# Layer 0 of a graph kernel: two low parts ahead of a read of sums, three rounded rows ahead of the rounded sums

### What is the reference?

```python
def L0(x, src, dst, eps, W1, b1, g1, be1, W2, b2, g2, be2):
    agg = segment_sum(x[src], dst)            # 6250 x 512
    h = (1.0 + eps) * x + agg
    h = relu(batch_norm(h @ W1 + b1, g1, be1))   # 6250 x 1024
    h = relu(batch_norm(h @ W2 + b2, g2, be2))   # 6250 x 512
    return x + h
def L1(x, src, dst, W, b, gamma, beta):
    agg = segment_sum(x[src], dst)
    h = where(indegree > 0, agg, x)
    return batch_norm(relu(h @ W.T + b), gamma, beta)
x = layernorm(x + L0(x, ...))
x = layernorm(x + L1(x, ...))
```

### Which lines change?

In layer 0, VectorE makes the low parts of the first two split rows of each tile ahead of `read_sums`, one more row ahead of `low_part`, and makes its selections and statistics at slightly other places among the rows. ScalarE makes three rounded rows ahead of `high_part` instead of two. Layer 1 is written out on its own; it has two split rows a tile, so its order is as before.

```diff
--- before.py
+++ after.py
@@ -711,25 +711,41 @@
                         v = of_use(dve, i, groups, g)
                         pair = dve.snap(before, min_val=0, max_val=z.PAIRS - 1)
                         first = [first_chunk(dve, tiles(i, h), g) for h in range(2)]
-                        read_sums(v, tiles(pair, 1), 1)
-                        low_rows(v, 0, first[0], 0, 2)
-                        low_part(v)
-                        if layer == 1:
+                        next_pair = within(dve, (v + 1) // groups, z.PAIRS, "v counts below pairs times groups")
+
+                        def next_selection():
+                            selection(v + 1, 0, tiles(next_pair, 0),
+                                      first_chunk(dve, tiles(next_pair, 0), dve.snap((v + 1) % groups)))
+
+                        if layer == 0:
+
+                            low_rows(v, 0, first[0], 0, 2)
+                            read_sums(v, tiles(pair, 1), 1)
+                            low_rows(v, 0, first[0], 2, 3)
+                            low_part(v)
+                            low_rows(v, 0, first[0], 3, 6)
+                            selection(v, 1, tiles(i, 1), first[1])
+                            low_rows(v, 0, first[0], 6, SPLIT)
+
+                            low_rows(v, 1, first[1], 0, 2)
+                            read_sums(v, tiles(i, 0), 0)
+                            low_rows(v, 1, first[1], 2, 4)
+                            next_selection()
+                            low_rows(v, 1, first[1], 4, 6)
+                            statistics(v, pair, 0, KM // 2)
+                            low_rows(v, 1, first[1], 6, SPLIT)
+                        else:
+                            read_sums(v, tiles(pair, 1), 1)
+                            low_rows(v, 0, first[0], 0, SPLIT)
+                            low_part(v)
                             counts(v, 0)
-                        low_rows(v, 0, first[0], 2, 5)
-                        selection(v, 1, tiles(i, 1), first[1])
-                        low_rows(v, 0, first[0], 5, SPLIT)
-
-                        read_sums(v, tiles(i, 0), 0)
-                        low_rows(v, 1, first[1], 0, 4)
-                        if layer == 1:
+                            selection(v, 1, tiles(i, 1), first[1])
+
+                            read_sums(v, tiles(i, 0), 0)
+                            low_rows(v, 1, first[1], 0, SPLIT)
                             counts(v, 1)
-                        next_pair = within(dve, (v + 1) // groups, z.PAIRS, "v counts below pairs times groups")
-                        selection(v + 1, 0, tiles(next_pair, 0),
-                                  first_chunk(dve, tiles(next_pair, 0), dve.snap((v + 1) % groups)))
-                        low_rows(v, 1, first[1], 4, 6)
-                        statistics(v, pair, 0, KM // 2)
-                        low_rows(v, 1, first[1], 6, SPLIT)
+                            next_selection()
+                            statistics(v, pair, 0, KM // 2)
                         statistics(v, pair, KM // 2, KM).then_inc(stats_done, 1)
                         dve.reg_mov(before, i)
                 uses = dve.snap(groups * z.PAIRS)
@@ -933,21 +949,28 @@
                         v = of_use(act, i, groups, g)
                         pair = act.snap(before, min_val=0, max_val=z.PAIRS - 1)
                         first = [first_chunk(act, tiles(i, h), g) for h in range(2)]
-                        high_rows(i, v, 0, first[0], 0, 2)
-                        high_part(v)
-                        load_own(v, tiles(i, 0), 0)
-                        load_own(v, tiles(i, 1), 1)
-                        high_rows(i, v, 0, first[0], 2, 6)
-                        read_product(v, pair, 0)
-                        high_rows(i, v, 0, first[0], 6, SPLIT)
-
-                        high_rows(i, v, 1, first[1], 0, 2)
-                        read_product(v, pair, 1)
                         if layer == 0:
+                            high_rows(i, v, 0, first[0], 0, 3)
+                            high_part(v)
+                            load_own(v, tiles(i, 0), 0)
+                            load_own(v, tiles(i, 1), 1)
+                            high_rows(i, v, 0, first[0], 3, 6)
+                            read_product(v, pair, 0)
+                            high_rows(i, v, 0, first[0], 6, SPLIT)
+                            high_rows(i, v, 1, first[1], 0, 2)
+                            read_product(v, pair, 1)
                             high_rows(i, v, 1, first[1], 2, 5)
                             read_product(v, pair, 2)
                             high_rows(i, v, 1, first[1], 5, SPLIT)
                             read_product(v, pair, 3)
+                        else:
+                            high_rows(i, v, 0, first[0], 0, SPLIT)
+                            high_part(v)
+                            load_own(v, tiles(i, 0), 0)
+                            load_own(v, tiles(i, 1), 1)
+                            read_product(v, pair, 0)
+                            high_rows(i, v, 1, first[1], 0, SPLIT)
+                            read_product(v, pair, 1)
                         act.reg_mov(before, i)
                 uses = act.snap(groups * z.PAIRS)
                 if layer == 0:
```

### What did one profiled run look like?

The page is one execution under the profiler, slowest core; times in us unless marked ns, Lnnn a source line. Parts: engine busy times, 40 slices in busy tenths (PEclk is TensorE's granted clock), DMA queues, the critical chain, the costliest instruction groups (busy, mean ns, idle before and its releaser), DMA issues. The chain is left out here.

```text
span 3125.1 us, 42637 instructions
## 1 busy us (share of the span) xinstructions
PE 2467.0 (79%) x9657; PEld 1595.6 (51%) x9658; DVE 1361.5 (44%) x2153; ACT 949.5 (30%) x1664; POOL 1548.5 (50%) x1729
## 2 busy tenths in 40 slices
PE   3878787778877777888998468887888787888865
PEld 2555455555545545557887434444444344444444
DVE  4444334344343434353333735444444354444447
ACT  2343334334334434445554611101111010101116
POOL 6555555555555555520000356666666656666623
PEclk8988888988888988899999779998999998988986
DMA  7565656566565666634221966666666666666648
GB/s 226 177 183 172 190 170 201 171 187 176 173 181 168 191 177 179 175 100 125 92 92 40 295 178 182 183 179 184 185 178 190 177 177 182 180 180 178 185 122 295
DMA packets 180571, 545.11 MB, mean 174 GB/s; under 512 B 48787, under 2 KB 51178, under 8 KB 175794
## 3 DMA queue, kind: packets, MB, share of 16 engines
q0 software_dynamic: 125120, 410.09, 45.5%
q1 hardware_dynamic: 33880, 78.23, 8.2%
q10 hardware_dynamic: 21544, 56.48, 5.6%
HBM read 493.06 MB, written 51.62 MB: 174 GB/s over the span
## 5 line engine op out<-in xcount | busy, mean ns | idle before, releaser
L796 PE MATMUL psum<-ring,select 128*125 x2600 | 1313.6, 629 | 62.1 <-issue 51.7
L563 POOL DMA_INDIRECT ring<-x_in,staged x782 | 742.6, 950 | 611.5 <-PE psum L796 316.8
L563 POOL DMA_INDIRECT ring<-x_d,staged x782 | 750.9, 960 | 469.3 <-issue 220.2
L796 PEld LDWEIGHTS psum<-ring,select 128*125 128x125 f32 x2600 | 500.3, 199 | 466.2 <-issue 415.2
L829 PE MATMUL psum<-sumsT_hi,w_hi 128*128 128x250 f32 x1248 | 417.8, 335 | 115.7 <-ACTq L914 52.2
L662 DVE TENSOR_TENSOR rows_lo<-ring,psum 128x512 fp32r<-128x512 f32 x400 | 269.5, 684 | 542.5 <-ACT psum L896 473.8
L781 PE MATMUL psum<-rows_hi,select_r 128*125 128x512 f32 x500 | 368.3, 737 | 170.2 <-DVE rows_lo L662 118.1
L894 ACT ACTIVATE rows_hi<-ring 128x512 fp32r x500 | 307.4, 624 | 342.9 <-issue 241.0
L829 PE MATMUL psum<-sumsT_hi,w_lo 128*128 128x250 f32 x1248 | 371.5, 298 | 16.3 <-issue 16.3
L829 PE MATMUL psum<-sumsT_lo,w_hi 128*128 128x250 f32 x1248 | 373.7, 299 | 10.1 <-issue 10.1
L829 PEld LDWEIGHTS psum<-sumsT_hi,w_hi 128*128 128x128 f32 x1248 | 263.4, 211 | 171.5 <-ACTq L914 69.7
(11 more groups left out here) (170 smaller groups left out, 2401.6 us busy)
## 6 DMA issues: line engine op xcount, KB each, us to landing
hidden_d<-of_layer ACTq DMA_DIRECT2D x25, 1000.0 KB
act_f<-hidden_d SPq DMA_DIRECT2D x24, 1000.0 KB
ring<-x_in,staged POOLq DMA_INDIRECT x782
ring<-x_d,staged POOLq DMA_INDIRECT x782
own<-x_in ACTq DMA_DIRECT2D x50, 224.0 KB
own<-x_d ACTq DMA_DIRECT2D x50, 224.0 KB
ring<-x_d SPq DMA_DIRECT2D x10, 1120.0 KB
x_d<-done_r SPq DMA_DIRECT2D x9, 1120.0 KB
```

The source lines that it names most:

```text
L563: nc.gpsimd.indirect_dma_start(slot(s), None, table, bass.IndirectOffsetOnAxis(ap=staged[:, s:s + 1], axis=0)).then_inc(gathered[s], 16)
L796: whole = nc.tensor.matmul(agg(h), select[h][:, WHOLE_AT.index(p), :], of_chunk(pe, first, place), start=False, stop=n + 1 == WINDOW, skip ...
```

### How fast was the old version?

| | |
|---|---|
| median of 3 runs | 3134.85 us (3134.72 to 3137.44) |
| profiled execution, its own time | 3126.8 us |
| its span in the trace | 3125.1 us |
| TensorE busy | 2467.0 us (79%) |
| GpSimd busy | 1548.5 us (50%) |
| VectorE busy | 1361.5 us (44%) |
| ScalarE busy | 949.5 us (30%) |
| mean granted TensorE clock | 0.891 |

### What was predicted before the run?

TensorE was taken as the engine that the others wait on in layer 0. The sum was 25 pairs times about 2.2 us lost, 55 us, giving 3190 us, range 3152 to 3222.

### Faster or slower?

Change in run time: +1.5%.

The changed kernel took 3179.11 us (median, 3175.16 to 3182.36) against 3132.9 us for the kernel before in the same comparison: a ratio of 1.0149, 95% interval 1.0136 to 1.0162. It is slower, by about 46 us.

A forecast was written before the change was run, and what follows sets the result against it.

The forecast's parts named there:

- The delay of the read: Layer 0, start of a pair: VectorE's read of the last sums starts 4.1 us later, TensorE idle all along.
- What comes back: Layer 0, third rounded chunk: first rows ready when the transposes end, returning about 1 us of the delay a pair.
- the pairs whose third rounded row was late: Layer 0 pairs where ScalarE waited 4.39 us for landing: later read hidden, but fourth row some 2 us later.
- The third rounded row: Layer 0, ScalarE: rounded sums now stand behind this row; where it lands late, the fourth comes some 2 us later.
- The middle read and layer 1: The second read, mid-pair, falls where VectorE is free and brings nothing; layer 1's order stays as it was.
- The strongest way to the other side: Layer 0: landing hides the later read in most pairs, 1 us of low-part waits goes in each: 3110 us; faster 0.10.

### Why was the prediction right, and which term was off?

The main cause is that VectorE reads the last sums of a pair later, and TensorE can do nothing but wait for that read: its idle time before the clear that follows the read grew from 73.2 to 178.0 us. With that one move made alone in the kernel before, the time was 1.0160 (1.0110 to 1.0209) of that of the kernel before; with that one move taken back from the changed kernel it was 0.9967 (0.9943 to 0.9990); the whole change measured 1.0149. These two kernels, and the others told of below, ran on another chip than the whole change, so ratios are compared.

**The delay of the read** was forecast at 4.1 us a pair, from ScalarE's first rounded row beginning 1.04 us behind the old read and two low parts behind that. It held: from the end of the statistics to the read, the median of 24 pairs was 3.14 us before and 7.23 us after, 4.1 us more. The Trainium skill, PSUM — Partial Sum Buffer, section Engine vs sequencer instructions, says that the queues of ScalarE and VectorE are strictly first in, first out. The traces agree: in one pair of the changed kernel the read of the sums came right after the low parts, at 888.47 us, though TensorE's last chunk into that bank had ended at about 877 us.

**What comes back** was the term that was mis-sized, and a step behind it was wrong. The prediction had about 1 us of the 4 returning in most pairs, and counted apart the pairs whose third rounded row was late: 2.2 us lost a pair in all, 55 us. Measured is 42.2 us over the stage, which is 1.8 us for each of the 24 pairs that begin with such a read, so some 2.3 us return; the whole loss is 46 us, and the time 3179.11 us where 3190 was forecast. The wrong step is the reading that the late rows waited for gathered rows to land (4.39 us in the pair shown). In each of the 24 pairs before the change that row began 0.38 us after ScalarE had issued the last of the loads of the nodes' own rows, which its queue holds ahead of it. Issuing them took 3.4 to 6.0 us in 10 pairs and 2.1 to 2.2 in the others. In the changed kernel it was slow in none, and over 24 pairs it fell from 82.0 to 51.1 us, so the late pairs were gone, and with them the 2 us that the prediction set down for their fourth row. On the other chip it came to 65.2 us with no low part ahead of the read, 50.7 with one, and 50.9 with two (two kernels): the late read ends the slow issues. Why they were slow isn't shown, nor how the 2.3 us divide between this and the rest. The third rounded chunk began 8.47 us after the transposes before, 5.36 us in the changed kernel, and 5.85 us with the read put back (means of 24 pairs), and that last kernel was only 0.33% faster than the kernel before; so not all of this earlier start is time won.

**The third rounded row** ahead of the rounded sums was seen as lost time where that row is late, and hardly as a gain. With it taken away alone from the changed kernel the ratio was 1.0172 (1.0115 to 1.0230), against 1.0149 (1.0136 to 1.0162) with it: no measured difference. It let the first product start 1.6 us sooner, but ScalarE's read of that product hardly moved (14.33 against 14.57 us behind the transposes).

**The middle read and layer 1** were said to bring nothing. The late read alone measured 1.0160; with the other moves on VectorE beside it (the read in the middle of a pair, the selections, one more low part) it was 1.0172 (1.0115 to 1.0230), no measured difference. From the last transposes of layer 0 to the end the trace has 1725.8 us before and 1723.9 us after.

**The strongest way to the other side** was that late landings would hide the later read in most pairs. Rows were late in 10 of 24 pairs, by the slow issuing of loads and not by landings, and the 30.9 us that went there stand against 104.8 us more of waiting for the sums.

**A part that the prediction left out** is TensorE's clock. The granted clock by stretch (us, busy us and instructions of PE, PEld, DVE, ACT and POOL, then the clock, the share of the DMA and GB/s), first of the kernel before, then of the kernel after:

```profile
807.30:809.60 2.30, 1.13 (x9) 0.90 (x9) 0.67 (x1) 2.18 (x5) 1.69 (x3) 0.98 0.96 330
857.50:864.20 6.70, 0.64 (x2) 0.00 (x0) 1.53 (x3) 0.83 (x2) 3.69 (x4) 0.74 0.68 224
864.20:870.00 5.80, 5.50 (x15) 3.77 (x16) 2.55 (x4) 4.09 (x8) 0.09 (x1) 0.50 0.72 231
```

```profile
879.00:889.00 10.00, 0.00 (x0) 0.00 (x0) 2.61 (x5) 3.99 (x8) 3.78 (x4) 0.60 0.68 229
889.40:894.50 5.10, 5.03 (x15) 3.69 (x16) 1.88 (x3) 1.24 (x3) 0.00 (x0) 0.50 0.24 65
894.50:898.00 3.50, 3.50 (x16) 2.30 (x15) 1.43 (x3) 3.10 (x6) 1.18 (x2) 0.99 0.16 52
```

Before the change some pairs waited only about 2 us for the sums, and the eight transposes ran at a granted clock of 0.98 (807.3 to 809.6, the 2.4 GHz level). In the pair where TensorE had waited 6.11 us the clock fell to 0.50, the 1.2 GHz level, for the transposes and the first chunks. With the later read TensorE stood idle for 10 us (GpSimd meanwhile issued 4 gathers, 879 to 889), and 0.50 is what it got until 894.5. Over the stage the transposes' mean went from 336 to 416 ns, and their busy time from 34.0 to 46.0 us, 0.5 us a pair. That isn't a net loss of the stage: the products with the weights took 354.0 us before and 341.8 after, and TensorE's whole busy time there fell from 1061.1 to 1048.7 us. The Trainium skill, TensorE: Matmul & The Clock Gate, section What's actually happening, has an idle array run at the lower of two clocks; the traces agree. No run here separates this part from the wait itself.

One thing the runs found beside the question: with the late read taken back, the rest of the change is 0.33% faster than the kernel before. Which of the third rounded row and the middle moves brings it wasn't tried by itself.

### What carries over to other kernels?

When an engine's queue is reordered, look for the read that the busiest engine stands idle for, and put nothing ahead of it that must first wait for a third engine: here two low parts of 0.69 us each delayed it by 4.1 us, since ScalarE began late. Price the delay by the wait that it adds, and expect part of it back where later waits shrink; here 104.8 us of added waiting became 42 us of time. The first low part ahead of the read cost 0.96% for 3.2 us of delay and the second 0.86% for 0.86 us, so the part that comes back isn't a fixed share. Before a named releaser is believed, look at what the same queue did just before: a row that in each of 24 pairs starts 0.38 us after the last load was issued is waiting for its own queue. One low part ahead and not two took more than half of the loss away (1.0063 against 1.0149), so the number of items ahead of such a read is worth a run.

### What did the runs show of the hardware that was not expected?

- ScalarE let 4.8 us pass at the start of each pair between its last read of a product and its first rounded row (4.81 us in the kernel before, 4.80 after, under "issue"), and VectorE 3.1 to 3.2 us in most pairs. The profile shows no wait there; in the program loads of registers, the loop's own instructions and, on ScalarE, the issue of a store stand in this place. They are about as long as the delay of 4.1 us that the change brought.
- The issues by which ScalarE loads a pair's own rows, the same in each pair, took 2.1 to 2.2 us in 14 of 24 pairs of the kernel before and 3.4 to 6.0 us in 10, each time with 1 to 4 gathers of GpSimd issued meanwhile. Three of the quick pairs had one or two gathers beside them as well, so what slows the issues stays open.
- ScalarE read the last product of a pair between 0 and 7.6 us after TensorE had ended it in the kernel before (median 2.9 us in 24 pairs; 906.6 to 912.9 us in one), with the releaser given as "remote". What this wait is for stays open, but it matters: VectorE's statistics of that product stand ahead of its read of the last sums. In the 7 pairs where the product was read 6.2 us late or more, TensorE then waited 5.9 to 7.3 us at the clear; in the 6 where it was read within 0.7 us, at most 0.14.
- The kernel before took 3132.9 us on one chip and 3091.8 us on another, 1.3% apart and nearly as much as the effect looked for, so kernels timed on different chips are to be compared by their ratios.
